# A step's scores one slot ahead of its mixes, and four PSUM banks used otherwise

## The chip, the cores and the metric

The kernel runs on one core of a Trainium2 chip. The metric is the device time of one execution in microseconds. The kernel before takes 2526.16 us (median of 3 runs, 2525.09 to 2526.91). The engines are PE (TensorE, matmuls), DVE (VectorE), ACT (ScalarE), POOL (GpSimd) and SP (SyncE, which here only issues DMAs). All arithmetic is in float32.

## The reference

One layer: gated slot attention on the normalized input, then a feed-forward part with 4-bit weights, each added to its input. Cut to the attention, which the change touches:

```python
q, k, v, w = (silu(causal_conv4(h @ Wx, cx)) for Wx in (Wq, Wk, Wv, Ww))   # v and w share cv
w    = l2norm(w, per head);  g = log_sigmoid(h @ Wf1 @ Wf2);  beta = sigmoid(h @ Wb)
# per head (16) and sequence (8 of 256 tokens), token by token:
Sk = Sk * exp(g)[None, :] + k[:, None] * (beta * w)[None, :]
Sv = Sv * exp(g)[:, None] + (beta * w)[:, None] * v[None, :]
s  = (q @ Sk) / sqrt(128);  a = softmax(s);  o = a @ Sv
# then
o = rmsnorm(o) * norm_w * sigmoid(h @ Wg1 @ Wg2 + bg2);  y = x + o @ Wo
```

## The kernel before

The work is cut into 64 tiles: a tile is one head and 512 tokens (two sequences of 256, four chunks of 128). A program step works on four tiles at once, each one stage further: `a` (projections, convolutions, the decay), `b` (scores against the state), `c` (softmax weights times state) and `d` (norm and output). So there are 67 steps: four written out for the first head, a loop over heads 1 to 15 with four steps in its body, and three at the end. Every engine runs its own list of these steps; the order inside a step is written by hand, engine by engine, and semaphores (`at_least(engine, semaphore, count)`) join the lists.

The recurrence over tokens is not run token by token. It is solved in a tree of 8 levels (`LV`): at level k, blocks of 2^k tokens are joined in pairs. For level k POOL *grows* the products of decays (`grow`, L481, two instructions, L494 and L497), ACT keeps them (`keep_half`, L770), PE turns them (`turn`, L982, into bank `lb`), ACT copies that (`turned`, L800, into one of three `lT`), PE multiplies them with masked own products (`score`, L998, L1003, into `xb[0]`), and DVE multiplies and adds into the state scores `sT` (`score` and `add`, L588, L593, L602). Level 0 of `sT` is written straight, after a `memset` of the other half (L652). For tile `c` POOL *weighs* the softmax numerators (`weigh`, L514), PE mixes (`mix`, L1017, into `xb[1]`), and DVE picks the result into `mix_own` (L614) or, for the last level, copies it into `mix_next` (L618).

The masked own products come from q times k inside each chunk: PE's own products (L1124, into bank `sbk`), ACT's copy with the factor `rho` (L890, into `a_own`), on DVE their diagonals (`alpha`, four instructions, L720) and a merge of two chunks (L725), and then POOL's products with seven level masks (`cut`, L505, one instruction for levels 0 to 2 and one for 3 to 6, into `a_lev`).

The softmax of a tile: PE turns `sT` (L1028, bank `sbk`), DVE adds the own part (`scores`, L694), takes the maximum (L698, L700), ACT exponentiates (`e`, L918), PE turns that (L1058, bank `sbk` again) and ACT copies it for POOL (L820). At the end of its way a tile has outputs in bank `ob` (L1033 to L1036, L1136, L1137); ACT squares them (L911), DVE multiplies them with the gate (`og`, L706), PE sums the squares into the first columns of `lb` (L1051, L1052), DVE makes `ms` (L632, L633), POOL its inverse root (`r`, L527), PE multiplies `og` with Wo into both `xb` banks (L1068), and DVE adds that to `resid` (L661).

The bank use before, one PSUM bank of 512 columns each: `pj[0]` projections of W and Q; `pj[1]` of K and V; `fb` decay, gate, turned W and V, products with the next chunk; `lb` turned levels and the sums of squares; `xb[0]` scores, `xb[1]` mixes, and both together the output product; `sbk` turned `sT`, turned `e`, own products; `ob` outputs.

The convolution of a projection is one tap on ACT (L780) and three on DVE (L581). In a step PE projects V of tile `b` first, then W, K and Q of tile `a`; DVE's V taps are the first thing in its step. The feed-forward part, after the attention, is not touched.

## Time and profile before

| | |
|---|---|
| median of 3 runs | 2526.16 us |
| the profiled execution: its time, its span | 2530.08 us, 2528.4 us |
| granted TensorE clock, mean of the span | 0.978 |
| busy share of PE, DVE, ACT, POOL | 85%, 73%, 65%, 57% |
| matmuls, DVE, ACT, POOL instructions | 11776, 4684, 3953, 1780 |

The page's 40 slices show three parts: a start of some 100 us, a level stretch to about 2090 us in which PE, DVE and ACT are 7 to 8 tenths busy in every slice and POOL 6 to 7 (the attention), and the feed-forward part. DMA is idle nearly everywhere. A busy share here is a mean over steps of some 31 us each, which repeat, so a single step can stand for the rest; the steps at the loop's top take longer. PE's busy time holds overlap of matmuls that follow one another, so the start of one matmul to the start of the next is the better measure of what PE needs. Where an instruction's duration is above what the same form takes elsewhere, it was held.

### The profile page before, as it was taken

Reading aid. Unit: us, or ns where it says so; the run is one execution under the profiler, and the core shown is the slowest. Engines: PE = TensorE matmul, PEld = TensorE weight load, DVE = VectorE, ACT = ScalarE, POOL = GpSimd, SP = SyncE. Lnnn points to the kernel's source line nnn. Section 1 sums busy time; section 2 is a strip of 40 time slices with the busy share of each in tenths; the row PEclk is TensorE's granted clock in tenths of the full one; section 3 lists DMA queues with packets and bytes.
Section 4 is the critical chain, followed back from the end, with each engine's and each line's share of the span. In section 5 each row is a group of like instructions: output and inputs, shape, how many; then the busy total and the mean of one; then the engine's idle time right before and its main releaser. Section 6 shows DMA issues by size and latency. Waiting matters only on the chain. (4 is left out here: it accounts for less than half of the span.)

```text
span 2528.4 us, 45486 instructions
## 1 busy us (share of the span) xinstructions
PE 2159.9 (85%) x11776; PEld 1593.3 (63%) x11776; DVE 1839.7 (73%) x4684; ACT 1654.3 (65%) x3953; POOL 1448.8 (57%) x1780
## 2 busy tenths in 40 slices
PE   6888888888888888888888888888888884889999
PEld 3666666666666666666666666666666663455555
DVE  4788888888888888888888888888888885641121
ACT  4777777777777777777777777777777762321111
POOL 4567676767666666666666676767666662110000
PEclk8999999999999999999999999999999995899999
DMA  1000000000000000000000000000000002000000
GB/s 51 4 8 8 8 6 8 5 9 5 9 4 10 4 11 4 11 4 11 4 11 4 11 4 11 4 11 4 11 4 11 4 1 53 1 9 1 8 9 9
DMA packets 50609, 22.42 MB, mean 9 GB/s; under 512 B 18656, under 2 KB 50144, under 8 KB 50400
## 3 DMA queue, kind: packets, MB, share of 16 engines
q1 hardware_dynamic: 50400, 20.55, 3.1%
q14 instruction: 190, 1.56, 0.2%
q8 instruction: 19, 0.31, 0.1%
HBM read 18.44 MB, written 2.10 MB: 8 GB/s over the span
## 5 line engine op out<-in xcount | busy, mean ns | idle before, releaser
L581 DVE SCALAR_TENSOR_TENSOR conv<-pj,taps,conv 128x510 f32<-128x510 f32 (+2 forms) x768 | 578.5, 753 | 65.1 <-issue 32.9
L494 POOL TENSOR_TENSOR scan<-halves,scan 128x256 f32<-128x256 f32 x448 | 324.8, 725 | 410.0 <-ACT halves L770 410.0
L998 PE MATMUL xb<-a_lev,lT 128*128 128x128 f32 x1792 | 298.1, 289 | 174.1 <-DVE part L593 99.8
L998 PEld LDWEIGHTS xb<-a_lev,lT 128*128 128x128 f32 x1792 | 240.9, 191 | 295.4 <-issue 215.3
L966 PE MATMUL pj<-normT,w_in 128*128 128x512 f32 x768 | 375.2, 612 | 42.5 <-DVE conv L581 42.5
L505 POOL TENSOR_TENSOR a_lev<-a_own,masks 128x768 f32<-128x768 f32 (+1 forms) x128 | 264.8, 2090 | 226.5 <-DVE a_own L725 226.5
L514 POOL TENSOR_TENSOR eP<-eT,halves 128x256 f32<-128x256 f32 x448 | 348.0, 783 | 0.2 <-ACT eT L820 0.2
L1017 PE MATMUL xb<-eP,halves 128*128 128x128 f32 x1792 | 295.3, 288 | 38.2 <-POOL eP L514 22.4
L614 DVE COPY_PREDICATED mix_own<-masks,xb 128x256 f32<-128x256 uint32 x448 | 270.8, 604 | 57.3 <-PE xb L1017 57.1
L497 POOL TENSOR_TENSOR scan<-halves 128x256 f32<-128x256 f32 x448 | 310.6, 693 | 0.0
L770 ACT ACTIVATE halves<-scan 128x512 f32<-128x512 f32 x448 | 299.3, 668 | 0.0
L780 ACT ACTIVATE conv<-pj,taps 128x512 f32<-128x512 f32 x256 | 175.0, 684 | 175.7 <-PE pj L966 89.1
L1017 PEld LDWEIGHTS xb<-eP,halves 128*128 128x128 f32 x1792 | 236.9, 192 | 73.0 <-issue 33.0
L966 PEld LDWEIGHTS pj<-normT,w_in 128*128 128x128 f32 x768 | 133.2, 193 | 151.9 <-issue 100.5
L1306 DVE TENSOR_TENSOR inter<-gelu,ffn 128x512 f32<-128x512 f32 x64 | 43.9, 687 | 250.2 <-PE ffn L1389 213.4
L593 DVE TENSOR_TENSOR part<-xb,halves 128x256 f32<-128x256 f32 x384 | 160.5, 418 | 82.5 <-PE xb L998 82.5
L800 ACT ACTIVATE lT<-lb 128x256 f32<-128x256 f32 x512 | 193.8, 378 | 39.5 <-PE lb L982 34.9
L602 DVE TENSOR_TENSOR sT<-sT,part 128x256 f32<-128x256 f32 x448 | 203.8, 455 | 8.7
L1351 ACT ACTIVATE gelu<-ffn 128x512 f32<-128x512 f32 x64 | 38.1, 595 | 241.2 <-PE ffn L1379 241.1
L982 PE MATMUL lb<-ident,halves 128*128 128x128 f32 x896 | 172.3, 274 | 1.4 <-DVE ms L633 1.0
L755 ACT ACT_TABLE_LOAD x128 | 164.2, 1283 | 2.2
L890 ACT ACTIVATE a_own<-sbk,rho 128x128 f32<-128x128 f32 x256 | 73.2, 368 | 102.7 <-PE sbk L1124 101.5
(159 smaller groups left out, 4567.0 us busy)
## 6 DMA issues: line engine op xcount, KB each, us to landing
w_in<-in_L_attn_Ww SPq DMA_DIRECT2D x16, 128.0 KB, 2.2
w_in<-in_L_attn_Wk SPq DMA_DIRECT2D x16, 128.0 KB, 2.2
w_in<-in_L_attn_Wq SPq DMA_DIRECT2D x16, 128.0 KB, 2.3
w_in<-in_L_attn_Wv SPq DMA_DIRECT2D x16, 128.0 KB, 2.3
wo_raw<-in_L_attn_Wo SPq DMA_DIRECT2D x16, 128.0 KB, 2.0
out<-resid SPq DMA_DIRECT2D x4, 512.0 KB, 3.0
resid<-in_L_attn_hidden_states SPq DMA_DIRECT2D x1, 1536.0 KB, 8.2
wf<-in_L_attn_Wf SPq DMA_DIRECT2D x16, 64.0 KB, 1.9
```

Source lines behind the costliest of these rows:

```text
L494: pool.tensor_tensor(walk(line, 0, (2 * h, P // h), (TT + h, 2), (1, h)), packed(half(i, k)[:, 0:SEQ], k), walk(line, h, (2 * h, P // h), ...
L497: pool.tensor_tensor(walk(line, SEQ, (2 * h, P // h), (TT + h, 2), (1, h)), packed(half(i, k)[:, SEQ:TT], k), walk(half(i, k), 2 * h - 1, ...
L505: pool.tensor_tensor(walk(a_lev[:, low], 0, (NS * P, n), (1, NS * P)), walk(a_own[:, 2], 0, (0, n), (1, NS * P)), walk(masks[:, low, 0], 0 ...
L514: pool.tensor_tensor(packed(eP[:, k, :], k), picked(eT[:, :], k), right(c, k), ALU.mult).then_inc(ep_done, 1)
L581: dve.scalar_tensor_tensor(dst, src, taps[:, n, KW - 1 - back:KW - back], dst, ALU.mult, ALU.add).then_inc(conv_done, 1)
L602: dve.tensor_tensor(picked(sT[:, :], k), picked(sT[:, :], k), packed(part[:, k % 2, :], k), ALU.add).then_inc(add_done, 2 if k == 7 else 1)
L614: dve.copy_predicated(picked(mix_own[:, :, :].rearrange("p c q -> p (c q)"), k), mask_all(k).bitcast(U32), packed(xb[1][:, 0:SEQ], k)).the ...
L770: act.activation(packed(half(i, k), k), moved(i, k), ACT.Copy).then_inc(keep_done, 2 if k == 6 else 1)
L800: act.activation(lT[:, k % 3].rearrange("p c m -> p (c m)"), lb[:, 0:NS * P], ACT.Copy).then_inc(lev_read, 1)
L966: last = pe.matmul(pj[n % 2][:, :], w_in[:, n, k, :], normT[:, k, cols(a.u, TT)], start=(k == 0), stop=(k == KT - 1))
L998: last = pe.matmul(xb[0][:, cols(n)], lT[:, k % 3, n, :], a_lev[:, k, n, :], start=True, stop=True)
L1017: last = pe.matmul(xb[1][:, cols(n)], left(c, k, n if k < 7 else 1 - n), eP[:, k, cols(n)], start=True, stop=True)
```

## The change

In PE's and DVE's step the score of a level stands one slot ahead: score 0 and its turn go before the outputs, and in slot k of the loop over levels stands score k + 1 beside mix k. The state scores are turned (L1028) no longer at the start of the next step but in slot 7, behind the own products and ahead of mix 7. The own products (L1124) go to `pj[1]` instead of `sbk`, so the projection of V waits until ACT has read them. The sums of squares go to the first columns of `ob` (`oss`), for which PE now waits for `og`. The output product goes through `ob` in two halves, the first once `ms` has been made, the second once DVE has added the first to `resid`; between them stands the projection of K. On DVE the three V taps are together, then the `memset`, score 0 and `ms`; the merge of `a_own` stands ahead of the scores, the diagonals `alpha` stay last. On POOL each `grow` of levels 3 to 6 stands ahead of the `weigh` that it followed. ACT's `turned` copies each stand one place earlier. No instruction's shape changes and none is added or dropped, but the outputs' two halves wait for each other.

In the lists of order below the line numbers of the changed kernel are 2 to 15 higher for the same code.

DVE, the end of a step and the start of the next, before. `scores` to `prods,alpha` are tile `b`'s softmax, tile `c`'s gate and tile `a`'s diagonals; the three `conv` are the V taps.

```order
L618 COPY mix_next<-xb 128x256
L694 SCALAR_TENSOR_TENSOR scores<-w_tok,alpha,sbk 128x128 x4
L698 TENSOR_REDUCE top<-scores 128x4
L700 TENSOR_SCALAR neg_top<-top 128x4
L706 TENSOR_TENSOR og<-ob,gate 128x512
L709 SCALAR_TENSOR_TENSOR den_eps<-den 128x4
L720 SCALAR_TENSOR_TENSOR prods,alpha<-a_own,ident 128x128 x4
L725 COPY_PREDICATED a_own<-below,a_own 128x256
L581 SCALAR_TENSOR_TENSOR conv<-pj,taps,conv 128x2x255
L581 SCALAR_TENSOR_TENSOR conv<-pj,taps,conv 128x2x254
L632 SCALAR_TENSOR_TENSOR ms<-lb,den_eps 128x2
L633 TENSOR_SCALAR ms<-lb 128x2
```

And after the change, the same place, to the zeroing of `sT`:

```order
L620 COPY mix_next<-xb 128x256
L701 COPY_PREDICATED a_own<-below,a_own 128x256
L709 SCALAR_TENSOR_TENSOR scores<-w_tok,alpha,sbk 128x128 x4
L713 TENSOR_REDUCE top<-scores 128x4
L715 TENSOR_SCALAR neg_top<-top 128x4
L721 TENSOR_TENSOR og<-ob,gate 128x512
L724 SCALAR_TENSOR_TENSOR den_eps<-den 128x4
L733 SCALAR_TENSOR_TENSOR prods,alpha<-a_own,ident 128x128 x4
L583 SCALAR_TENSOR_TENSOR conv<-pj,taps,conv 128x2x255
L583 SCALAR_TENSOR_TENSOR conv<-pj,taps,conv 128x2x254
L583 SCALAR_TENSOR_TENSOR conv<-pj,taps,conv 128x2x253
L633 MEMSET sT 128x128x2
```

The merge (L725, now L701) has moved from behind the alpha products to ahead of the scores, and `ms` from between the V taps to behind the zeroing and score 0, which follow here.

PE, the end of a step, before: mix 6, own products, products with the next chunk, score 7, mix 7, two of the outputs, and then the turned state scores with the next step.

```order
L1017 MATMUL xb<-eP,halves 128x128 x2
L1124 MATMUL sbk<-qT,kT 128x128 x4
L1130 MATMUL fb<-qT,kT 128x128 x2
L1003 MATMUL xb<-a_next,lT 128x128 x2
L1017 MATMUL xb<-eP,scan 128x128 x2
L1136 MATMUL ob<-mix_own,v_rho 128x128
L1137 MATMUL ob<-mix_own,v_rho 128x128
L1028 MATMUL sbk<-ident,sT 128x128 x4
```

After:

```order
L1009 MATMUL xb<-a_next,lT 128x128 x2
L1021 MATMUL xb<-eP,halves 128x128 x2
L1135 MATMUL pj<-qT,kT 128x128 x4
L1141 MATMUL fb<-qT,kT 128x128 x2
L1106 MATMUL sbk<-ident,sT 128x128 x4
L1021 MATMUL xb<-eP,scan 128x128 x2
L1148 MATMUL ob<-mix_own,v_rho 128x128
L1149 MATMUL ob<-mix_own,v_rho 128x128
```

Score 7 stands ahead of mix 6, and the turned state scores (L1028, now L1106) ahead of mix 7.

PE, from the projection of W (`pj`, 128x256) to the first mix, before:

```order
L961 MATMUL pj<-normT,w_in 128x256 x4
L1051 MATMUL lb<-den_eps,anti 128x1
L1052 MATMUL lb<-ones,o_sq 128x1
L1051 MATMUL lb<-den_eps,anti 128x1
L1052 MATMUL lb<-ones,o_sq 128x1 x3
L1058 MATMUL sbk<-ident,e 128x128 x4
L1068 MATMUL xb<-wo_n,og 128x256 x4
L982 MATMUL lb<-ident,halves 128x128 x2
L966 MATMUL pj<-normT,w_in 128x512 x2
L1077 MATMUL fb<-g1T,wg 128x512
L998 MATMUL xb<-a_lev,lT 128x128 x2
L982 MATMUL lb<-ident,halves 128x128 x2
```

After:

```order
L1048 MATMUL ob<-den_eps,anti 128x1
L1049 MATMUL ob<-ones,o_sq 128x1 x3
L1004 MATMUL xb<-a_lev,lT 128x128 x2
L991 MATMUL lb<-ident,halves 128x128 x2
L1057 MATMUL sbk<-ident,e 128x128 x4
L1070 MATMUL ob<-wo_n,og 128x256 x2
L977 MATMUL pj<-normT,w_in 128x512 x2
L1070 MATMUL ob<-wo_n,og 128x256 x2
L1081 MATMUL fb<-g1T,wg 128x512
L1004 MATMUL xb<-a_lev,lT 128x128 x2
L991 MATMUL lb<-ident,halves 128x128 x2
L1021 MATMUL xb<-eP,halves 128x128 x2
```

Score 0 and a turn now stand ahead of the turned `e`; the output product is in two, around the projection of K; the first turn stands further ahead, before the projection of W.

The diff, cut to its core (ACT's moved `turned` calls are all of one kind):

```diff
+        oss = ob[:, 0:NC]
...
 # POOL, step
+                    grow(b, 3)
                     weigh(0)
-                    grow(b, 3)
                     weigh(1)
+                    grow(b, 4)
                     weigh(2)
-                    grow(b, 4)
...
 # DVE, step
                     tap_back(b, V, 2)
+                    tap_back(b, V, 3)
+                    if b is not None:
+                        at_least(dve, s_full, b.times(1))
+                        dve.memset(not_picked(sT[:, :]), 0.0).then_inc(zero_done, 1)
+                        score(0)
                     if d is not None:
                         at_least(dve, den_ready, d.times(1, 1))
                         at_least(dve, oss_full, d.times(1, 1))
                         at_least(dve, r_ready, d.times(1))
-                        dve.scalar_tensor_tensor(ms[:, NS:NC], lb[:, NS:NC], 1.0 / P, den_eps[:, NS:NC], ALU.mult, ALU.add)
+                        dve.scalar_tensor_tensor(ms[:, NS:NC], oss[:, NS:NC], 1.0 / P, den_eps[:, NS:NC], ALU.mult, ALU.add)
...
-                    tap_back(b, V, 3)
...
+                    def resid_sum(n):
+                        if d is None:
+                            return
+                        at_least(dve, r_ready, d.times(1, 1))
+                        at_least(dve, y_full, d.times(2, n + 1))
+                        for m in range(2):
+                            ch = 2 * n + m
+                            acc = resid[:, d.u * NC + ch, :]
+                            last = dve.scalar_tensor_tensor(acc, ob[:, cols(m, HID)], r[:, ch:ch + 1], acc,
+                                                            ALU.mult, ALU.add)
+                        last.then_inc(y_read, 1)
+                    resid_sum(0)
                     if a is not None and a.u == 0:
                         dve.wait_ge(taps_in[W], a.times(4, 16))
                     tap_back(a, W, 1)
+                    resid_sum(1)
...
                     for k in range(LV):
-                        if b is not None:
-                            score(k)
-                            if k >= 2:
-                                add(k - 1)
-                            if k == LV - 1:
+                        if b is not None and k < LV - 1:
+                            score(k + 1)
+                            if k >= 1:
                                 add(k)
+                            if k == LV - 2:
+                                add(k + 1)
                         if c is not None:
                             mix(k)
...
+                    if a is not None:
+                        at_least(dve, own_read, a.times(1, 1))
+                        dve.sem_inc(mix_seen, 1)
+                        dve.copy_predicated(a_own[:, 2:4, :], walk(below[:, :], 0, (0, NS), (1, P)).bitcast(U32),
+                                            a_own[:, 0:2, :]).then_inc(merged, 1)
...
-                        at_least(dve, own_read, a.times(1, 1))
+                        at_least(dve, merged, a.times(1, 1))
                         for ch in range(NC):
                             last = dve.scalar_tensor_tensor(prods[:, ch, :], a_own[:, ch, :], 1.0, ident[:, :],
                                                             ALU.mult, ALU.mult, accum_out=alpha[:, a.u % 2, ch:ch + 1])
                         last.then_inc(alpha_ready, 1)
-                        at_least(dve, alpha_ready, a.times(1, 1))
-                        dve.sem_inc(mix_seen, 1)
-                        dve.copy_predicated(a_own[:, 2:4, :], walk(below[:, :], 0, (0, NS), (1, P)).bitcast(U32),
-                                            a_own[:, 0:2, :]).then_inc(merged, 1)
...
 # PE, step
+                        if n == V:
+                            at_least(pe, own_read, a.times(1, 1))
...
+                    turn(0)
                     project(a, W)
                     if d is not None:
                         at_least(pe, osq_done, d.times(1, 1))
                         at_least(pe, den_ready, d.times(1, 1))
+                        at_least(pe, og_done, d.times(1, 1))
...
+                    score(0)
+                    turn(1)
...
+                    def out(n):
+                        if d is None:
+                            return
+                        if n == 0:
+                            if d.u == 0:
+                                at_least(pe, wo_ready, d.g + 1)
+                            at_least(pe, ms_ready, d.times(1, 1))
+                        else:
+                            at_least(pe, y_read, d.times(2, 1))
+                        for m in range(2):
+                            last = pe.matmul(ob[:, cols(m, HID)], og[:, cols(2 * n + m)], wo_n[:, :], start=True, stop=True)
+                        last.then_inc(y_full, 1)
+                    out(0)
                     project(a, K)
+                    out(1)
...
                     for k in range(LV):
-                        score(k)
-                        turn(k + 1)
+                        if k < LV - 1:
+                            score(k + 1)
+                            turn(k + 2)
+                        if k == 7 and b is not None:
+                            at_least(pe, add_done, b.times(LV, LV))
+                            at_least(pe, et_read, b.times(1))
+                            for ch in range(NC):
+                                last = pe.transpose(sbk[:, cols(ch)], sT[:, cols(ch)], ident[:, :])
+                            last.then_inc(s_full, 1)
                         mix(k)
...
-                                last = pe.matmul(sbk[:, cols(ch)], kT[:, cols(ch)], qT[:, cols(ch)], start=True, stop=True)
+                                last = pe.matmul(pj[1][:, cols(ch)], kT[:, cols(ch)], qT[:, cols(ch)], start=True, stop=True)
...
                         at_least(pe, mix_read, c.times(LV, LV - 1))
+                        at_least(pe, y_read, c.times(2))
```

## Rows read from the trace of the kernel before

**Rows 1.** Waits, 250 to 2000 us: engine, line, waited for; total us, times, longest.

```profile
POOL a_lev L505 <- DVE a_own L725: 204.0, 56, 3.7
...
DVE part L593 <- PE xb L1003: 60.2, 55, 1.2
```

**Rows 2.** Timeline, start of a step: start, us, engine, line, operation, count, [idle].

```profile
1007.39 0.42 DVE L618 COPY mix_next<-xb 128x256 f32<-128x256 f32 x1
...
1007.53 0.66 PE L1028 MATMUL sbk<-ident,sT 128*128 128x128 f32 x4 [0.52 <-DVE sT L602]
...
1008.23 1.12 DVE L694 SCALAR_TENSOR_TENSOR scores<-w_tok,alpha,sbk 128x128 f32<-128x128 f32 x4 [0.42 <-PE sbk L1028]
...
1010.96 0.29 DVE L720 SCALAR_TENSOR_TENSOR prods<-a_own,ident 128x128 f32<-128x128 f32 x1
...
1011.87 0.67 ACT L780 ACTIVATE conv<-pj,taps 128x512 f32<-128x512 f32 x1
...
1012.57 1.53 DVE L581 SCALAR_TENSOR_TENSOR conv<-pj,taps,conv 128x510 f32<-128x510 f32 x2
...
1012.65 4.14 POOL L505 TENSOR_TENSOR a_lev<-a_own,masks 128x768 f32<-128x768 f32 x2 [3.66 <-DVE a_own L725]
...
1014.95 1.89 PE L1068 MATMUL xb<-wo_n,og 128*128 128x256 f32 x8
...
1016.90 1.88 PE L966 MATMUL pj<-normT,w_in 128*128 128x512 f32 x4
...
1018.62 1.02 PE L1077 MATMUL fb<-g1T,wg 128*128 128x512 f32 x2
...
1019.67 0.71 PE L998 MATMUL xb<-a_lev,lT 128*128 128x128 f32 x4
...
1020.43 0.61 PE L1017 MATMUL xb<-eP,halves 128*128 128x128 f32 x4
...
1020.78 0.63 DVE L588 TENSOR_TENSOR sT<-xb,halves 128x256 f32<-128x256 f32 x1
...
1021.23 1.31 DVE L614 COPY_PREDICATED mix_own<-masks,xb 128x256 f32<-128x256 uint32 x1
...
1022.13 1.71 DVE L581 SCALAR_TENSOR_TENSOR conv<-pj,taps,conv 128x508 f32<-128x508 f32 x2
```

**Rows 3.** Timeline, end of that step and start of the next.

```profile
1035.03 0.68 PE L1017 MATMUL xb<-eP,halves 128*128 128x128 f32 x4 [0.37 <-POOL eP L514]
...
1035.54 1.06 PE L1124 MATMUL sbk<-qT,kT 128*128 128x128 f32 x8
...
1036.44 0.61 PE L1130 MATMUL fb<-qT,kT 128*128 128x128 f32 x4
...
1036.69 1.14 ACT L890 ACTIVATE a_own<-sbk,rho 128x128 f32<-128x128 f32 x4 [1.61 <-PE sbk L1124]
...
1038.76 0.42 DVE L618 COPY mix_next<-xb 128x256 f32<-128x256 f32 x1
...
1038.94 0.72 POOL L494 TENSOR_TENSOR scan<-halves,scan 128x256 f32<-128x256 f32 x1 [1.74 <-ACT halves L770]
...
1039.62 0.73 POOL L497 TENSOR_TENSOR scan<-halves 128x256 f32<-128x256 f32 x1
```

**Rows 4.** Timeline, first head: POOL's masks beside DVE's products.

```profile
84.83 4.15 POOL L505 TENSOR_TENSOR a_lev<-a_own,masks 128x768 f32<-128x768 f32 x2
...
85.91 0.88 DVE L642 SCALAR_TENSOR_TENSOR prods<-e,w_tok 128x128 f32<-128x128 f32 x1
...
86.72 2.42 DVE L642 SCALAR_TENSOR_TENSOR prods<-e,w_tok 128x128 f32<-128x128 f32 x1
...
89.07 0.86 DVE L642 SCALAR_TENSOR_TENSOR prods<-e,w_tok 128x128 f32<-128x128 f32 x1
```

**Rows 5.** Timeline around the loop's top: POOL's first mask, DVE's V taps.

```profile
1044.04 1.81 POOL L505 TENSOR_TENSOR a_lev<-a_own,masks 128x768 f32<-128x768 f32 x1 [3.69 <-DVE a_own L725]
...
1046.54 1.53 DVE L581 SCALAR_TENSOR_TENSOR conv<-pj,taps,conv 128x510 f32<-128x510 f32 x2 [2.68 <-issue]
```

More of the change, by code:

```diff
@@ L814, in step @@
                     tap(b, V)
+                    turned(0)
                     tap(a, W)
@@ L832, in step @@
                                            ).then_inc(beta_ready, 1)
-                    turned(0)
+                    turned(1)
                     tap(a, K)
@@ L840, in step @@
                         act.activation(gate[:, :], fb[:, :], ACT.Sigmoid, bias=bias_g[:, :]).then_inc(gate_read, 1)
-                    turned(1)
+                    turned(2)
                     keep_half(b, 4)
                     silu(b, V)
-                    turned(2)
+                    turned(3)
                     group_ahead(0)
@@ L848, in step @@
                     tap(a, Q)
-                    turned(3)
+                    turned(4)
                     group_ahead(1)
@@ L857, in step @@
                                        ).then_inc(tok_read, 1)
-                    turned(4)
+                    turned(5)
                     group_ahead(2)
@@ L868, in step @@
                     keep_half(a, 0)
-                    turned(5)
+                    turned(6)
                     group_ahead(3)
@@ L878, in step @@
                         last.then_inc(vt_read, 1)
-                    turned(6)
+                    turned(7)
                     group_ahead(4)
@@ L882, in step @@
                     keep_half(a, 1)
-                    turned(7)
                     if a is not None:
@@ L889, in step @@
                         for ch in range(NC):
-                            last = act.activation(a_own[:, ch, :], sbk[:, ch * P:(ch + 1) * P], ACT.Copy,
+                            last = act.activation(a_own[:, ch, :], pj[1][:, ch * P:(ch + 1) * P], ACT.Copy,
                                                   scale=rho[:, a.u % 2, ch:ch + 1])
@@ L971, in turn @@
                     def turn(k):
-                        if b is None or k == LV:
+                        if b is None or k >= LV:
                             return
-                        if k == 0:
-                            at_least(pe, ms_ready, b.times(1, -1))
                         if k < 7:
@@ L989, in score @@
                         at_least(pe, lev_read, b.times(LV, k + 1))
-                        if k == 0:
-                            at_least(pe, y_read, b.times(2, -3))
-                        else:
-                            at_least(pe, x_read, b.times(LV, k))
+                        at_least(pe, x_read, b.times(LV, k))
                         if k < 7:
@@ L1010, in mix @@
                             return
-                        if k == 0:
-                            at_least(pe, y_read, c.times(2))
-                        else:
+                        if k > 0:
                             at_least(pe, mix_read, c.times(LV, k))
@@ L1019, in mix @@
                         last.then_inc(mix_full, 1)
-                    if c is not None:
-                        at_least(pe, add_done, c.times(LV, LV))
-                        at_least(pe, own_read, c.upto(2))
-                        if isinstance(c.g, int):
-                            at_least(pe, et_read, c.times(1))
-                        for ch in range(NC):
-                            last = pe.transpose(sbk[:, cols(ch)], sT[:, cols(ch)], ident[:, :])
-                        last.then_inc(s_full, 1)
                     if d is not None:
@@ L1059, in step @@
                         last.then_inc(et_full, 1)
-                    if d is not None:
-                        if d.u == 0:
-                            at_least(pe, wo_ready, d.g + 1)
-                        at_least(pe, og_done, d.times(1, 1))
-                        at_least(pe, x_read, LV * d.upto(2))
-                        for n in range(2):
-                            for m in range(2):
-                                last = pe.matmul(xb[n][:, cols(m, HID)], og[:, cols(2 * n + m)], wo_n[:, :], start=True, stop=True)
-                            last.then_inc(y_full, 1)
-                    turn(0)
+                    def out(n):
[11 more added lines that the diff above has]
+                    out(0)
                     project(a, K)
+                    out(1)
                     if c is not None:
```

27 lines of the change are left out of this document (7 added, 20 removed).

## The prediction

> **What bounds the kernel now.** I read the page's slices first, then the list of waits, then the timeline of one step, and last a short window of the first head, where two engines meet over the same memory. The attention takes the first four fifths of the span as 67 like steps, and no engine is full in it, so a step is a ring of dependences, and the ring's length is the time. The reader is to see in the waits that no wait is large: the score products and VectorE (DVE) wait for each other by about 1 us a step, and the longest wait of all, POOL's 3.7 us for the merge of `a_own` ahead of its masks ("the cut"), is one where POOL has nothing else to do [rows 1]. To find the ring I follow one step, with the copy of the last mix as its zero (1007.39) and the next such copy, 31.37 later, as its end [rows 2, 3].
>
> From the tap of W on (DVE, 1022.13) the ring is: two taps of W, projection Q on PE, its copy, the taps of K, the squares of W, `kT`, POOL's first growth and `rho`, POOL's seventh weighing, and the mix of level 6 on PE, which does wait for that weighing (0.37) and starts at 1035.03 [rows 2, 3]. So from the W taps to that mix 12.90 pass; nothing in this stretch is reordered among the links, only the scores beside it. From the mix of level 6 to the copy of the last mix it is another 3.73 [rows 3], and from the copy to the W taps 14.74 [rows 2].
>
> **The change part by part.** *The end of a step.* Before, PE does mix 6, own products, products with the next chunk, score 7 and mix 7, while DVE waits for score 7 (the 1.2 us wait of rows 1), and only after two further additions come the state scores. Now score 7 stands ahead of mix 6, and the turned state scores stand between the own products and mix 7. On PE that is: mix 6 to own products 0.51, own products 0.90, next products 0.45 (half as many), turned scores 0.45 (as many passes), and from the start of mix 7 to DVE 0.70, as from the turned scores to DVE at 1007.53 [rows 2, 3]. Sum 3.01 against 3.73: 0.7 won. DVE's additions 6 and 7 must be done before the turned scores; they have some 1.8 us for it. They now run beside POOL's weighings instead of an idle POOL; that costs 0, or up to one POOL instruction of 0.72 less the slack; I take 0 and keep +0.3 for the range.
>
> *The bank of K and V.* Own products go to `pj[1]`; V's projection must wait until they are read. ScalarE (ACT) begins that reading 1.66 after mix 6 and V stands some 1.4 behind the copy, so it is over by then: nothing [rows 3].
>
> *The merge and POOL's cut.* The merge comes before the scores instead of after the alpha products, so POOL's wait of 3.66 [rows 2] goes. What is late next is POOL's own third growth. It starts 3.91 after mix 6 and ends at 1039.62 + 0.73, 5.32 after mix 6 [rows 3]; with the shorter end that is 2.3 after the copy. The cut, 4.14 long, now lies from 2.3 to 6.4 instead of 5.3 to 9.4 [rows 2].
>
> *What DVE does in those microseconds.* The scores start at about 0.8 (copy 0.42, the merge about as long), and 2.73 later, as at 1008.23 and 1010.96, the four alpha products: at 3.5, in the middle of the cut [rows 2]. They read `a_own` and `ident`, both in SBUF. Before, POOL stands idle there and each takes 0.29 [rows 2]. What the same instruction on two SBUF tiles does beside a cut is seen in the first head: the first product takes 0.88 and ends at 86.79, about where the first of the two masks must end; the second takes 2.42 and ends at 89.14, 0.16 behind the end of the second (84.83 + 4.15); the third, beside POOL's next instruction, takes 0.86 [rows 4]. They alternate, one DVE instruction for one of POOL's. So the first alpha product gets through between the two masks (the first is 1.81 long [rows 5]), the second waits to the cut's end at 6.4, and with the last two, 0.2 each, DVE is free at about 7.1. The V taps run unheld beside the cut at 1012.57, so only such products are held [rows 2].
>
> [...]
>
> *From alpha to the W taps.* Before, the V taps start 5.18 after the copy. Now 7.1. Three taps 2.15 (two take 1.53), the zeroing with its gap 0.3, score 0 0.45 (1020.78 to 1021.23), the two small `ms` operations 0.2: `ms` is there at 10.2 [rows 2]. PE waits for it, as the first half of the outputs overwrites its bank. How long: PE needed 7.42 from the turned scores to the outputs (1007.53 to 1014.95); without the former (0.5), with score 0 and one turn (0.76, 1019.67 to 1020.43) and the first turn (0.2), it is ready at 0.5 + 6.92 + 0.98 = 8.4 [rows 2]. So 1.9 of the hold is not hidden. Behind `ms` all is PE's row: half the outputs 0.86 (as many columns as half of K), K 1.72 (1016.90 to 1018.62), second half 0.86, gate 0.86, score and turn 0.76, 0.70 to DVE, and mix 0 on DVE 0.90 to the W taps [rows 2]. 10.3 + 0.86 + 1.72 + 0.86 + 0.86 + 0.76 + 0.70 + 0.90 = 16.96, against 14.74. The second half's wait for the first sum into `resid` is hidden by K. The own-mix products, which stood beside the old cut, no longer lie on this stretch: DVE does them while PE works off its row.
>
> *Sum of a step.* 16.96 + 12.90 + 3.01 = 32.87, against 31.37: 1.5 longer. Growing ahead of weighing moves no link, since POOL waits for ACT there. The loop's top is apart: there DVE stands 2.68 before the V taps [rows 5], behind the last instruction of the step. Now the hold and that gap lie over each other in part, and POOL's and PE's jumps, so far under waits, may show; I take 0 for these 15 steps, and -0.5 to +2 each for the range. The Trainium skill (Runtime: NRT & Kernel Launch, section Instruction fetch mechanics) says that a taken branch out of the current window stalls its engine until the target is fetched; that speaks for the upper end. No row shows POOL's or PE's jump alone.
>
> 64 tiles less 15 loop tops, and less three steps of the start and end that are not full: 46 steps x 1.5 = 69 us. The profiled execution took 2530.08 (span 2528.4), so 2599; the median of the runs is 2526.16, 4 below it, so on their scale **2595 us**.
>
> **The rivals.** *Alpha gets through.* If the four products pass as one between the two masks, or the cut starts more than a microsecond later, DVE is free for the V taps at 0.8 + 3.64 + 0.70 = 5.1 (scores to the tap of V on ACT to DVE, 1008.23, 1011.87, 1012.57 [rows 2]), and the outputs start when PE is ready, at 8.4 instead of 10.3. The step is 30.97, 0.4 shorter: 46 x 0.4 = 18, 2508 us. This is the one on the other side; it decides from the point where less than 1.5 of the hold reaches `ms`. For it speaks that only one window of the trace shows four products beside a cut; against it that this window shows the alternation three times running, and that the cut begins a full 1.2 ahead of alpha.
>
> *The hold is absorbed.* The W taps come later, but projection Q and the K chain catch up, because DVE waits about a microsecond a step for scores behind Q [rows 1]. If two thirds of the 2.2 were caught up, the step would be even: 2526. Against it: the mix of level 6 waits for POOL, not for DVE, and POOL for ACT's chain behind Q.
>
> *The loop's top shows.* Jumps of PE or POOL that were hidden cost 2 us on each of 15 tops: 69 + 30, 2625 us. For it: DVE's own gap of 2.68 [rows 5]; against it: PE has 1.9 us of slack before the outputs.
>
> That the change does not do what it says I exclude: its waits follow the order of each engine.
>
> **How the numbers follow.** The likeliest case, 2595, with its own range 2555 to 2622 (0.6 to 1.8 a step, tops within 0.5): 0.71. Alpha gets through, 2508, spread 2485 to 2521: 0.16. Absorbed, 2515 to 2545: 0.08, half of it within 0.2%. Loop's top, 2622 to 2640: 0.05. A measurement of this kernel can tell about 0.2%, 5 us. Faster by more than that 0.17, within it 0.05, slower 0.78. The range 2508 to 2622 leaves out half of the second case and the last one.
>
> **What would show it.** Right: POOL's cut follows its third growth without the 3.7 us wait; of the four alpha products the first takes about 1 us and the second over 2; PE waits nearly 2 us for `ms` before the first outputs; from the copy to the W taps 17 us; from mix 6 to the copy 3.0. Wrong: alpha products of 0.29 each beside the cut, or a step under 31.4. If the products are held and the step is still not longer, the ring behind the W taps is not what I took it for.

## The result, and the profile after

The changed kernel takes 2729.85 us (median of 4 runs, 2727.73 to 2732.18) against 2525.62 us (4 runs) of the kernel before on the same chip: 1.0809 times as long, 95% interval 1.0791 to 1.0828, 204 us more. The prediction was 2595 us, with a range of 2508 to 2622: the side was right, the size was not.

First the page's busy times (busy us, share of the span of 2726.0 us, instructions), and three of the waits from 250 to 2000 us (engine, line, what it waited for: total us, times, longest us), which answer to [rows 1]:

```profile
PE 2279.7 (84%) x11776; PEld 1674.4 (61%) x11776; DVE 2059.8 (76%) x4684; ACT 1637.1 (60%) x3953; POOL 1452.8 (53%) x1780
...
POOL r L529 <- DVE ms L641: 228.8, 50, 5.7
...
PE xb L1009 <- issue: 52.9, 50, 1.1
...
PE xb L1004 <- ACT lT L809: 24.9, 13, 2.1
```

DVE has the same 4684 instructions and is busy for 2059.8 us, against 1839.7 before. POOL's 3.7 us wait for the merge ahead of the cut is gone, as predicted; in its place it waits up to 5.7 us for `ms`, behind the cut. The last two lines are PE's waits ahead of score 7 and, in a head's first step, ahead of score 0.

The start of a step, from the copy of the last mix (zero, 1019.50) to the W taps, the stretch of [rows 2] (start, us, engine, line, operation, count, [idle before]):

```profile
1019.50 0.42 DVE L620 COPY mix_next<-xb 128x256 f32<-128x256 f32 x1 [0.83 <-PE xb L1021]
...
1020.17 1.12 DVE L709 SCALAR_TENSOR_TENSOR scores<-w_tok,alpha,sbk 128x128 f32<-128x128 f32 x4
...
1021.32 0.69 DVE L713 TENSOR_REDUCE top<-scores 128x4 f32<-128x512 f32 x1
...
1021.66 4.13 POOL L507 TENSOR_TENSOR a_lev<-a_own,masks 128x768 f32<-128x768 f32 x2
1022.04 1.46 DVE L715 TENSOR_SCALAR neg_top<-top 128x4 f32<-128x4 f32 x1
1023.42 0.68 DVE L721 TENSOR_TENSOR og<-ob,gate 128x512 f32<-128x512 f32 x1
...
1024.02 1.80 DVE L724 SCALAR_TENSOR_TENSOR den_eps<-den 128x4 f32<-128x4 f32 x1
1025.74 0.28 DVE L733 SCALAR_TENSOR_TENSOR prods<-a_own,ident 128x128 f32<-128x128 f32 x1
...
1026.59 2.30 DVE L583 SCALAR_TENSOR_TENSOR conv<-pj,taps,conv 128x510 f32<-128x510 f32 x3
...
1029.66 0.16 DVE L640 SCALAR_TENSOR_TENSOR ms<-ob,den_eps 128x2 f32<-128x2 f32 x1
...
1029.91 1.13 PE L1070 MATMUL ob<-wo_n,og 128*128 128x256 f32 x4 [1.31 <-DVE ms L641]
...
1035.78 1.27 DVE L616 COPY_PREDICATED mix_own<-masks,xb 128x256 f32<-128x256 uint32 x1 [0.39 <-PE xb L1021]
...
1036.69 0.88 DVE L583 SCALAR_TENSOR_TENSOR conv<-pj,taps,conv 128x508 f32<-128x508 f32 x1
```

The reader is to see three things. The cut starts 2.16 behind the copy. Two instructions on four columns each, `neg_top` and `den_eps`, take 1.46 and 1.80 us beside it; with POOL idle, in the first run below, they take 0.17 and 0.15. And `alpha`, of which the prediction speaks, comes behind the cut and takes 0.28 each. The V taps stand at 7.09, `ms` at 10.16, PE's first output half waits 1.31 for it, and the W taps stand at 17.19.

The end of the step before it, the stretch of [rows 3]:

```profile
1014.91 0.95 DVE L604 TENSOR_TENSOR sT<-sT,part 128x256 f32<-128x256 f32 x1
...
1016.35 0.71 PE L1021 MATMUL xb<-eP,halves 128*128 128x128 f32 x4 [0.57 <-DVE mix_own L616]
1016.41 0.74 POOL L496 TENSOR_TENSOR scan<-halves,scan 128x256 f32<-128x256 f32 x1
1016.68 1.63 DVE L604 TENSOR_TENSOR sT<-sT,part 128x256 f32<-128x256 f32 x2
```

Mix 6 on PE now waits for DVE, not for POOL, since DVE's additions into `sT` take 0.95, and the last two 1.63. From mix 6 to the copy pass 3.15.

And the granted clock in 2-us windows, another step (window: length, PE busy with its instructions, granted clock, DMA share, GB/s):

```profile
974.00:976.00 2.00, 1.35 (x10) 1.00 0.09 26
976.00:978.00 2.00, 0.92 (x6) 0.78 0.01 0
978.00:980.00 2.00, 2.00 (x10) 0.50 0.02 1
980.00:982.00 2.00, 2.00 (x18) 0.87 0.00 0
...
990.00:992.00 2.00, 0.47 (x5) 0.69 0.02 8
992.00:994.00 2.00, 1.46 (x7) 0.50 0.05 5
994.00:996.00 2.00, 2.00 (x8) 0.50 0.00 0
996.00:998.00 2.00, 2.00 (x5) 0.60 0.00 0
```

PE waits 1.08 us ahead of score 7 (977.34), and near the end of that wait the clock falls from 2.4 to 1.2 GHz for about 3 us (a *dip*). The last four windows are the head's first step, which follows: PE waits 2.07 us ahead of score 0 (992.54), the clock falls within that wait and stays low for nearly 7 us. In the kernel before no window from 260 to 2000 us lies under 1.00. Here 117 of 870 lie under 0.95, and what is lacking, (1 - clock) times 2 us, sums to 88.8 us; this sum is called the lost clock below. Half of it, 44 us, lies in those 13 first steps, behind waits of 1.7 to 2.1 us ahead of score 0, the rest behind the wait ahead of score 7.

### The profile page after: what moved, and what is told of

It reads as the page before. It is cut to its first block and busy times, and to the rows that moved or that the text cites. A ratio compares the mean times of both kernels' runs of the same rounds, so it can differ in the third digit from the quotient of the medians.

```text
span 2726.0 us, 45410 instructions
## 1 busy us (share of the span) xinstructions
PE 2279.7 (84%) x11776; PEld 1674.4 (61%) x11776; DVE 2059.8 (76%) x4684; ACT 1637.1 (60%) x3953; POOL 1452.8 (53%) x1780
## 5 line engine op out<-in xcount | busy, mean ns | idle before, releaser
L1004 PEld LDWEIGHTS xb<-a_lev,lT 128*128 128x128 f32 x1792 | 250.7, 195 | 205.8 <-issue 142.1
L1021 PE MATMUL xb<-eP,halves 128*128 128x128 f32 x1792 | 314.3, 301 | 69.5 <-DVE mix_own L616 68.3
L516 POOL TENSOR_TENSOR eP<-eT,halves 128x256 f32<-128x256 f32 x448 | 338.3, 767 | 0.2 <-ACT eT L830 0.2
L499 POOL TENSOR_TENSOR scan<-halves 128x256 f32<-128x256 f32 x448 | 327.2, 730 | 0.0
L1021 PEld LDWEIGHTS xb<-eP,halves 128*128 128x128 f32 x1792 | 249.5, 201 | 116.4 <-DVE mix_own L616 84.5
L604 DVE TENSOR_TENSOR sT<-sT,part 128x256 f32<-128x256 f32 x448 | 300.8, 671 | 14.2 <-DVE sT L604 7.8
L529 POOL TENSOR_TENSOR r<-ms,minus_half 128x4 f32<-128x4 f32 x64 | 70.9, 1108 | 311.4 <-DVE ms L641 311.4
L977 PEld LDWEIGHTS pj<-normT,w_in 128*128 128x128 f32 x768 | 143.1, 200 | 151.1 <-issue 99.9
L1070 PE MATMUL ob<-wo_n,og 128*128 128x256 f32 x512 | 154.4, 429 | 67.4 <-DVE ms L641 64.2
L1070 PEld LDWEIGHTS ob<-wo_n,og 128*128 128x128 f32 x512 | 102.2, 212 | 119.3 <-DVE ms L641 49.6
```

Of the source, the lines that this page charges most:

```text
L499: pool.tensor_tensor(walk(line, SEQ, (2 * h, P // h), (TT + h, 2), (1, h)), packed(half(i, k)[:, SEQ:TT], k), walk(half(i, k), 2 * h - 1, ...
L516: pool.tensor_tensor(packed(eP[:, k, :], k), picked(eT[:, :], k), right(c, k), ALU.mult).then_inc(ep_done, 1)
L604: dve.tensor_tensor(picked(sT[:, :], k), picked(sT[:, :], k), packed(part[:, k % 2, :], k), ALU.add).then_inc(add_done, 2 if k == 7 else 1)
L977: last = pe.matmul(pj[n % 2][:, :], w_in[:, n, k, :], normT[:, k, cols(a.u, TT)], start=(k == 0), stop=(k == KT - 1))
L1004: last = pe.matmul(xb[0][:, cols(n)], lT[:, k % 3, n, :], a_lev[:, k, n, :], start=True, stop=True)
L1021: last = pe.matmul(xb[1][:, cols(n)], left(c, k, n if k < 7 else 1 - n), eP[:, k, cols(n)], start=True, stop=True)
```

## The experiments

All were timed in three rounds against the kernel before on the same chip. Steps are given from copy to copy; places in a step (V taps, W taps, `ms`) are medians over undisturbed steps, read from the timelines of 260 to 2000 us, where no single step is named. "Undisturbed" is an ordinary step (not the first of a head) without a dip of the clock: 31.33 before. The changed kernel's, read in the run with the loop written out and in the one with fillers, is 33.6 to 33.8; in its own trace, where dips lie in most of the steps, 16 of the 19 steps without one take 33.9.

### The merge alone, undone and done

The first run puts the merge back behind alpha; the second does that part alone in the kernel before.

```diff
 # e1_merge_late: changed kernel          # e2_merge_early: kernel before, + and - swapped
-  copy_predicated(a_own[:, 2:4, :], below ...)   # ahead of the scores
   ...
   alpha: 4 x scalar_tensor_tensor(prods, a_own, ident)
+  copy_predicated(a_own[:, 2:4, :], below ...)   # behind alpha
```

> The changed kernel with the merge of the own products put back behind the alpha products, so that POOL's two masks run where they ran before the change. Theory H (what the early masks hold on VectorE is the main loss): neg_top falls from 1.46 to about 0.17 us and den_eps from 1.80 to about 0.15 us, the V taps start 4.5 to 5.2 us behind the copy of the last mix instead of 7.1, the W taps 15.5 to 16.5 instead of 17.2, the step is 1.0 to 2.0 us shorter and the kernel takes 2605 to 2670 us. Rival O (the new order itself, score 0 and two output halves in a chain, is what costs; the holds lie beside it): the V taps start earlier but the W taps stay near 17, and the kernel stays within 2715 to 2745 us.

> The kernel before with one part of the change alone: the merge ahead of the scores, so that the masks run from about 2.2 us behind the copy of the last mix. Theory H: neg_top and den_eps take 1.4 to 1.8 us each instead of 0.15 to 0.17, the V taps start 7 to 8 us behind the copy instead of 5.2, the step grows by 1.0 to 2.5 us from 31.4, and the kernel takes 2590 to 2680 us, 65 to 155 more than before. Rival O: the hold is taken up by waits that follow, the step stays within 0.2 us and the kernel within 2515 to 2540 us; a third possibility, that the own-mix products, no longer held, pay for it, gives 2480 to 2525.

Measured: 2654.11 us (ratio 1.0533, 1.0504 to 1.0561), 76 less than the changed kernel, and 2549.48 us (1.0095, 1.0078 to 1.0112), 25 more than before. In the first, `neg_top` takes 0.175 and `den_eps` 0.152 us, the V taps stand at 4.7 to 5.3 and the undisturbed steps take 32.0 to 32.8, their median 32.28. In the second the step is 31.91, and DVE's rows show the same holds, smaller for `neg_top`:

```profile
1020.29 0.60 DVE L708 TENSOR_SCALAR neg_top<-top 128x4 f32<-128x4 f32 x1
...
1021.41 1.80 DVE L717 SCALAR_TENSOR_TENSOR den_eps<-den 128x4 f32<-128x4 f32 x1
```

So the early masks cost time in either order: about 1.4 us a step in the changed kernel by this run, 1.6 to 1.7 by the next, and 0.58 in the kernel before, less than expected. The V taps go from 5.17 to 6.66 there, yet `ms`, which stood between them, only from 7.33 to 8.09. In the new order `ms` stands behind all three V taps, the zeroing and score 0, and nearly the whole hold reaches it (10.3 against 8.45 in the run with the holds taken away; medians).

### The holds taken away, the masks left early

```diff
 # e3_psum: nothing on DVE beside the masks with only SBUF operands
+  top   = xb[0][:, 384:388]        # unused half of score bank 0
+  ident_p = xb[0][:, 256:384]      # copy of ident, made once by PE; alpha reads it
-  den_eps = ...                    # ahead of alpha
+  den_eps = ...                    # in slot 7, ahead of mix 7
+  PE, score 0: at_least(pe, alpha_ready, b.times(1, 1))   # bank order
 # e9_top: top alone
```

> The changed kernel with the masks as early as the change puts them, but with nothing on VectorE beside them that reads two SBUF operands or runs from SBUF to SBUF alone: the maximum and a copy of the identity for alpha lie in the unused half of score bank 0, and den_eps is computed behind mix 6, where VectorE waits. Theory H: neg_top 0.17 to 0.25 us, alpha's four not later than 2.6 us behind the copy, the V taps at 4 to 4.8 us instead of 7.1, the W taps at 14.5 to 15.5, the step 1.5 to 2.7 us shorter, 2550 to 2640 us. Rival O: the time stays within 2715 to 2745 us.

> The changed kernel with one relocation out of three: the maximum alone in PSUM, so that neg_top is not held; den_eps and alpha stay as they were. Theory H1 (what is held waits until the mask in flight ends, so the end of the second mask, some 6.3 us behind the copy, sets when the V taps start, whatever stands in the queue): neg_top falls from 1.46 to 0.17 us, but den_eps or alpha waits in its place, the V taps still start at 6.8 to 7.1, and the kernel takes 2715 to 2735 us. Theory H2 (each held instruction has a price of its own): the V taps start at about 5.8 us and the kernel takes 2640 to 2665 us.

Measured: 2616.30 us (1.0366, 1.0349 to 1.0384), 113 less than the changed kernel, undisturbed step 32.03; and with `top` alone 2697.59 (1.0675, 1.0657 to 1.0692), 32 less. DVE and POOL at a step's start, with everything moved:

```profile
910.24 4.14 POOL L508 TENSOR_TENSOR a_lev<-a_own,masks 128x768 f32<-128x768 f32 x2
...
911.48 0.16 DVE L723 TENSOR_SCALAR neg_top<-xb 128x4 f32<-128x4 f32 x1
...
912.26 0.28 DVE L737 SCALAR_TENSOR_TENSOR prods<-a_own,xb 128x128 f32<-128x128 f32 x1
...
913.93 1.53 DVE L584 SCALAR_TENSOR_TENSOR conv<-pj,taps,conv 128x510 f32<-128x510 f32 x2 [0.76 <-ACT conv L793]
```

and with `top` alone (copy at 1008.09):

```profile
1010.26 4.26 POOL L507 TENSOR_TENSOR a_lev<-a_own,masks 128x768 f32<-128x768 f32 x2
...
1010.65 0.16 DVE L715 TENSOR_SCALAR neg_top<-xb 128x4 f32<-128x4 f32 x1
...
1011.45 0.65 DVE L724 SCALAR_TENSOR_TENSOR den_eps<-den 128x4 f32<-128x4 f32 x1
1012.02 0.28 DVE L733 SCALAR_TENSOR_TENSOR prods<-a_own,ident 128x128 f32<-128x128 f32 x1
1012.23 2.43 DVE L733 SCALAR_TENSOR_TENSOR prods<-a_own,ident 128x128 f32<-128x128 f32 x1
...
1015.02 1.52 DVE L583 SCALAR_TENSOR_TENSOR conv<-pj,taps,conv 128x510 f32<-128x510 f32 x2
```

The first shows `neg_top` and alpha at full speed beside a running cut (`den_eps` no longer stands there): the masks were not too early, the operands lay in the wrong memory. The second shows what the prediction had in mind: free `neg_top`, and it is the second alpha product that takes 2.43, as in [rows 4], and the V taps still stand at 6.9. DVE's queue reaches the V taps at the end of the second mask, whichever instruction stands there. The 32 us lie between the two theories, though the queue follows the first; they go with V taps 0.1 to 0.4 earlier and with fewer dips (73 us lost against 89); I have not parted the two.

### The additions

```diff
 # e4_part: the two partial products in the bank of the state scores
-  part = sb("part", [P, 2, 256])
+  part = sbk as [P, 2, 256]
+  DVE, score 1: at_least(dve, et_read, b.times(1))
 # e5_free: e3 and e4 together
```

> The changed kernel with the two partial products of the state scores written to the bank of the state scores instead of SBUF, so that the additions read one operand from PSUM. Theory A (the additions are held by POOL's growths and weighings, and the way from the W taps to mix 6 is longer by it): an addition takes 0.4 to 0.5 us instead of a mean of 0.67, W taps to mix 6 goes from 13.5 to 12.8 to 13.1 us, the step falls by 0.3 to 0.7 us and the kernel takes 2685 to 2712 us. Rival: the additions lie beside PE's waits, and it takes 2722 to 2735 us; writing the products to PSUM may cost VectorE up to 0.1 us each, which gives 2735 to 2770.

> Both relocations at once in the changed kernel: the maximum, alpha's identity and the two partial products in PSUM, den_eps behind mix 6. Theories H and A together, as two separate terms: 2616 (the first relocation alone) less 21 (the second alone, 2729.85 to 2708.56) is 2595; between 2575 and 2605 us they add up, and the ordinary step is 31.4 to 31.8 us. Rival: the two terms overlap (the additions are off the path once the step starts earlier), and it stays within 2608 to 2625 us.

Measured: 2708.56 us (1.0737, 1.0719 to 1.0755) and, together, 2517.17 (0.9969, 0.9958 to 0.9980). An addition takes 0.411 instead of 0.676 us. Alone it gained 21 us, as expected; together with the first relocation 99, which neither theory allowed. The undisturbed steps do nearly add up: 33.7 as the change stands, 32.9 with the additions freed (0.8 less), 32.03 with the masks' holds gone (1.7 less), 31.03 with both (2.7 less). What does not add up is the clock: freeing the additions alone raised the lost clock to 100.0 us (steps of 34.3 and 35.9 among those of 32.9), while both together lowered it to 15.4, all of it in first steps of a head.

### The clock

Matmuls that nobody reads, put where PE waits: ahead of score 0 at a head's first step, of output half 0, and of score 7.

```diff
 # e7_filler; also on top of e4 (e10_part_filler) and of e3 (e11_psum_filler)
+  if a.u == 0: 4 x matmul(xb[1][:, 256:512], ident, normT)     # ahead of score(0)
+  3 x matmul(xb[1][:, 256:512], ident, normT)                  # ahead of out(0)
+  at_least(pe, conv_done, a.times(12, 9))                      # pj[0] has been read
+  2 x matmul(pj[0][:, 256:512], ident, normT)                  # ahead of score(7)
```

> The changed kernel with matmuls that nobody reads in three of TensorE's waits: three ahead of output half 0, two ahead of score 7, four ahead of score 0 at the loop's top (0.3 to 0.45 us each at full clock). Theory C (the dips of the granted clock to 0.50 come from TensorE's new waits and cost time themselves): the dips get rare or end, lost clock falls from some 89 us to under 30, and the kernel takes 2690 to 2722 us. Rival: the dips lie beside waits and cost next to nothing, and the kernel stays within 2722 to 2740 us; if the fillers outlast the waits, it takes up to 2770 us.

> The changed kernel with the partial products in PSUM and with the filler matmuls, to measure the additions without dips of the clock. Theory AC (the partial products alone gave only 21 us because more dips took the rest: their undisturbed steps were 32.9 us against 33.7 with fillers alone): 2680 less 62 steps of 0.8 us, 2622 to 2640 us, lost clock under 10 us. Rival: the additions are worth some 21 us in any case, 2652 to 2666 us.

> The changed kernel with the maximum, alpha's identity and den_eps moved out of the masks' way, and with the filler matmuls. Theory HC: undisturbed steps of 32.0 us and no others, so 2680 less 62 steps of 1.7 us, 2565 to 2585 us. Rival: fillers ahead of output half 0 come on the path once the V taps start early, and it is not faster than the relocation alone, 2600 to 2630 us.

Measured: 2680.12 us (1.0615, 1.0597 to 1.0632), lost clock 1.7 us; 2633.73 (1.0415, 1.0398 to 1.0433), lost 0.0; 2646.06 (1.0471, 1.0454 to 1.0489), lost 15.3. So the dips of the changed kernel are worth 50 us, more than either theory said; the three places were filled together, so what each gives is not shown. Without dips its ordinary steps are 33.6 to 33.8 and a head's first step 35.3, and the freed additions are worth 46 us instead of 21: dips had hidden the rest. The third went to its rival, and beyond that one's 2630: once `ms` comes early the fillers are on the path, and steps of 32.96 stand where 32.03 were.

### The loop's top

```diff
 # e6_unroll, and e12_before_unroll from the kernel before; e8_best is e5 so written
-  with eng.Fori(1, H) as g:
+  for g in range(1, H):          # 15 heads written out, but for SP's list
```

> The changed kernel with the loop over heads 1 to 15 written out, so that no engine branches back; the instructions of each step and their order are the same. Theory L (15 loop tops cost 2.7 us each over an ordinary step in the changed kernel, since ScalarE's late start now stands ahead of score 0): every step takes 33.9 to 34.5 us, and the kernel 2675 to 2705 us. Rival: the longer first step of a head comes from its weights, the clock or from waits on the DMAs and not from the branch, and the kernel stays within 2715 to 2745 us; if code that is written out is fetched more slowly than a loop, it is over 2745.

> The kernel before with the loop over heads 1 to 15 written out, nothing else. A loop top costs it 33.1 less 31.35, 1.75 us, 15 times: 26 us, so 2495 to 2503 us if the branch is the whole of it. Against that stands the fall of 39 us that writing out the loop gave with both relocations; 2480 to 2490 would say that the relocations gain nothing once no loop is left. Rival: the longer first step of a head comes from elsewhere, 2520 to 2530 us.

> The changed kernel with both relocations and the loop over the heads written out. If holds, additions and loop tops are separate terms: the run with both relocations, less 15 to 16 loop tops of 1.4 to 2.7 us, so 21 to 43 us less than that run, and 2535 to 2580 us. If the loop's top is no term of its own, the same as the run with both relocations within 6 us.

Measured: 2685.83 us (1.0647, 1.0622 to 1.0673), 44 less; 2557.74 (1.0111, 1.0094 to 1.0128), 30 more than before; 2477.73 (0.9811, 0.9795 to 0.9828), 39 less than with the loop; its 2535 to 2580 was too high, the difference of 21 to 43 right. In all three a head's first step, where no dip falls in it, is within 0.1 us of the others (31.57 against 33.1 in the kernel before), so the loop's top makes that difference. But the kernel before, written out, lies outside all its ranges: it has dips that it did not have (41.0 us of lost clock, steps of 32.7 to 33.7 among those of 31.5), and its undisturbed steps are 0.19 longer. I had counted the branches alone; why dips come without them is not shown. And in the changed kernel about half of what a head's first step takes more is a dip: 37.1 less 34.0 is 3.1 over the ordinary ones (medians), with fillers 35.3 less 33.7 is 1.6, with the branch still there. That is no more than the 1.8 of the kernel before, so ScalarE's late start ahead of score 0 adds nothing to the loop's top but the dip.

### POOL's order

The prediction held that growing ahead of weighing moves nothing.

```diff
 # e13_pool_filler: changed kernel with fillers; e14_before_pool: + and - swapped, kernel before
-  grow(b,3) weigh(0) weigh(1) grow(b,4) weigh(2) grow(b,5) weigh(3) grow(b,6) weigh(4) weigh(5)
+  weigh(0) grow(b,3) weigh(1) weigh(2) grow(b,4) weigh(3) grow(b,5) weigh(4) grow(b,6) weigh(5)
 # e15_best_pool: e8 with the + line
```

> The changed kernel with POOL's growths and weighings back in the order of the kernel before, and with the filler matmuls (which alone gave 2680 us with additions of 0.66 us). Theory P (it is POOL's new order, a part of the change, that lays its work over the additions): an addition takes under 0.5 us on average, and the kernel 2620 to 2645 us, as with the partial products in PSUM. Rival S (it is that VectorE's additions and POOL's work have moved against each other by the new start of the step, whatever POOL's order): additions stay at 0.6 to 0.7 us, and the kernel takes 2665 to 2695 us.

> The kernel before with one part of the change alone, POOL's new order of growths and weighings. Theory P: its additions grow from 0.45 to 0.6 us or more, and with seven of them in a step, of which some are beside waits, the kernel takes 2545 to 2580 us. Rival S: additions stay under 0.5 us, 2515 to 2535 us.

> The fastest kernel so far (both relocations, loop written out, 2477.73 us) with POOL's order of before. Both theories: its additions read PSUM and are held by neither order, so the additions stay at 0.41 us and the time within 2468 to 2488 us; outside of that POOL's order matters by when its own results are ready, and not by what it holds.

Measured: 2647.04 us (1.0472, 1.0454 to 1.0489), 33 less than with fillers alone, additions 0.509 us against 0.659; 2586.44 (1.0249, 1.0222 to 1.0276), 58 more than before, additions 0.663 against 0.451; 2476.73 (0.9801, 0.9785 to 0.9817), no change against 2477.73. So POOL's order alone costs the kernel before 58 us (0.47 in an undisturbed step, 31.80; lost clock 25.6 us), and in the changed kernel it is the larger part of the additions' hold (0.15 of the 0.25 over the 0.41 with products in PSUM). The order is not the only thing that does this: the kernel before with its loop written out keeps POOL's order, and its additions take 0.662 too, three of the seven 0.8 to 1.0 each, while its undisturbed step is 0.19 longer and not 0.47. So a mean of the additions is no price by itself. Timelines of that order in the kernel before, and then of the kernel before itself, at the fifth growth:

```profile
988.25 0.81 POOL L494 TENSOR_TENSOR scan<-halves,scan 128x256 f32<-128x256 f32 x1 [0.72 <-ACT halves L770]
988.46 0.87 DVE L602 TENSOR_TENSOR sT<-sT,part 128x256 f32<-128x256 f32 x1
```

```profile
968.33 0.41 DVE L602 TENSOR_TENSOR sT<-sT,part 128x256 f32<-128x256 f32 x1
968.34 1.08 POOL L494 TENSOR_TENSOR scan<-halves,scan 128x256 f32<-128x256 f32 x1 [1.61 <-ACT halves L770]
```

In the kernel before the addition starts 0.01 ahead of the growth, takes 0.41, and it is the growth that takes 1.08. In the new order the addition starts 0.21 behind the growth and takes 0.87. In these two pairs whoever is second pays. The Trainium skill (SBUF — State Buffer, section Who interferes with whom) says that the order of issue decides who blocks; these two pairs agree.

## Why the prediction was wrong

*The cut's place and the V taps: the time right, the instructions wrong.* The cut starts at 2.16 (2.3 was said), the V taps at 7.09 (7.1), `ms` at 10.16 (10.2), the first output half at 10.41 (10.3), the W taps at 17.19 (16.96). But "only such products are held" failed: held are `neg_top` and `den_eps`, which stand ahead of alpha and which the sum had at their old 0.17 and 0.15. That the time came out alike was luck in part: the queue waits for the second mask's end whichever instruction stands there, as the run with `top` alone shows. The Trainium skill (SBUF — State Buffer, section Who interferes with whom) counts `tensor_scalar`, when its operands meet certain conditions, among the operations that can contend. `neg_top` is one, from SBUF to SBUF, and `den_eps` has two SBUF inputs as alpha has; the prediction asked only of alpha whether it is held. `top` (0.69) and `og` (0.68) passed unheld.

*The ring behind the W taps: mis-sized.* 12.90 + 3.01 = 15.91 were said to follow the W taps. With the additions freed (and fillers) it is 32.92 - 17.38 = 15.54, 0.4 shorter than said, while the W taps come 0.4 later; that this step agrees with the 32.87 of the forecast is these two cancelling. As the change stands the ring is about 16.54 (33.72 - 17.18, with fillers). The step that failed is "growing ahead of weighing moves no link, since POOL waits for ACT there", with the allowance of 0.3 for additions: POOL's order moves no link of POOL's own, but beside it DVE's additions are held. They cost 0.8 us a step (33.72 against 32.92, with fillers), of which POOL's new order makes 0.54 (33.18 with the old one); the rest goes with the shift of the step. With them an undisturbed step is 33.7 instead of 32.87: 0.83 x 46 = 38 us.

*The loop's tops: the wrong value.* "I take 0 for these 15 steps" left out that the masks and the additions hold DVE in these steps as in the others. Without dips they take 35.3 against 33.1: 15 x 2.2 = 33 us. The rival that named them had another cause, a jump that shows.

*The clock: not foreseen.* 50 us, by the run with fillers. Nothing in the prediction priced it; the trace of before has no window under 1.00 in that stretch.

38 + 33 + 50 = 121 of the 135 us that the forecast lacks (2729.85 - 2595). Of the other 14 the last two steps, which the sum left out, take 5.3 (29.77 and 26.38 with fillers, 26.70 and 24.14 before); the rest I cannot assign. By cause, from the changed kernel's undisturbed step: the masks' holds 1.7 us and, once these are gone, the additions 1.0 us, and the new order without either is 0.3 us *shorter* than before (31.03 against 31.33). *Alpha gets through* fell by its mechanism too: with the masks early the V taps stood at 5.0 to 5.2 (medians), as early as it wanted, only in the runs where `top` and alpha's identity had left SBUF and `den_eps` its place. *The hold is absorbed* fell in the kernel's whole length.

What stays open is which property of PE's work makes the clock fall. PE waits 1.1 us ahead of score 7 in the changed kernel, and the kernel before has waits of PE of up to 1.1 us too, for DVE's parts ahead of a score, without a dip; dips came when its loop was written out. With both holds taken away PE still waits 1.03 ahead of score 7, and no ordinary step has a dip. So the length of that wait alone does not decide.

## What to carry to other kernels

Before work of POOL is moved, list every DVE instruction that it will then stand beside, the four-column ones too, and ask of each whether its operands lie in SBUF alone; a bank of PSUM with an unused half can take such an operand and end the hold. An order on POOL that is free by POOL's own waits can cost its neighbour, so it is priced on DVE's rows and then by the step, since additions of 0.66 us went with a step 0.47 us longer in one run and 0.19 in another. And when a ring gets new waits on PE, read the granted clock before adding up gains: two changes worth 113 and 21 us alone were worth 213 together. What the relocations alone would give the kernel before was not run. The relocated, written-out kernel takes 2478 us (ratio 0.98), with PE busy for 87% of the span against 85% before:

```profile
PE 2157.6 (87%) x11777; PEld 1604.5 (65%) x11777; DVE 1797.2 (73%) x4684; ACT 1630.8 (66%) x3953; POOL 1403.6 (57%) x1780
```

## What the runs showed of the hardware that I had not expected

- A TENSOR_SCALAR on 128x4 elements from SBUF to SBUF is held by POOL's running mask: 1.46 us instead of 0.17. With its input in PSUM it takes 0.16 beside the same mask.
- The granted clock fell to 0.50 for about 3 us at waits of PE of 1.1 us, and for nearly 7 us at one of 2 us in a head's first step, at the same places in head after head; a few unread matmuls in those waits gave 50 us back. Waits of 1.0 to 1.1 us in the kernel before and in the one without holds had no such dip in ordinary steps.
- Writing out the loop over the heads made the kernel before 30 us slower, and the version without holds 39 us faster.
- An addition of 128x256 with both inputs in SBUF takes 0.41 to 0.42 us when POOL stands idle and a mean of 0.68 in the changed kernel, up to 0.98 behind a POOL instruction; with one input in PSUM it takes 0.41 throughout.
